# First attention lot projected in plain fp32, with the rounding and the low parts of all weights made later

### Which function is being tuned?

```python
# linear attention with a gate
qkv  = (x @ w_qkv).reshape(b, t, 3, H, D);  q, k, v = qkv[:, :, 0], qkv[:, :, 1], qkv[:, :, 2]
gate = sigmoid((x @ w_gate).reshape(b, t, H, D))
q, k = elu(q) + 1.0, elu(k) + 1.0
k_cum = cumsum(k, axis=1)
kv    = cumsum(k[..., None, :] * v[..., :, None], axis=1)
out   = einsum('bthj,bthij->bthi', q, kv) / (einsum('bthj,bthj->bth', q, k_cum)[..., None] + 1e-06)
x = layernorm(x + (out * gate).reshape(b, t, H * D) @ w_out)
# feed-forward, two experts for each token, chosen by the token itself
h   = mod(x[:, :2].sum(axis=1).astype(int32), E);  sel = stack([h, mod(h + 1, E)], axis=1)
acc = sum over e of any(sel == e) / 2 * (maximum(x @ W1[e] + b1[e], 0) @ W2[e] + b2[e])
x = layernorm(x + acc)
```

### What was edited?

The first lot is projected by one fp32 matmul where there were three in fp32r, from the loaded weights and from a plain turned copy of `x` (`xt_whole`). Values of the first lot go to the banks `ps_o`, and its gates are made after keys are turned and scores are made. GpSimd rounds six blocks and ScalarE only blocks 0 and 1. VectorE makes the low parts of 2, 3, 5 and 7 ahead of unit 0, those of 0 and 1 behind unit 0, and those of 4 and 6 behind unit 1. GpSimd's spreading of `b2` moves behind one more half round. TensorE turns the identity six times while it waits for `x` and three times after turning `x`.

```diff
+        xt_whole = xt_all[:, 0:3, :].rearrange("p t d -> p (t d)").rearrange("p (b d) -> p b d", b=B)
-        W_ORDER = (0, 1, 4, 6, 2, 3, 5, 7)
+        ROUNDED = (2, 3, 5, 7, 4, 6)
 # GpSimd
-            for i in (4, 6, 5, 7):
-                pool.wait_ge(w_in[i], 16)
-                nc.gpsimd.tensor_copy(w_hi[:, i, :], w_full[:, i, :]).then_inc(w_hi_vg_ready, 1)
+            for i in ROUNDED:
+                pool.wait_ge(w_in[i], 32 if i < GROUPS else 16)
+                nc.gpsimd.tensor_copy(w_hi[:, i, :], w_full[:, i, :]).then_inc(w_hi_late_ready, 1)
...
             half(0, 0)
+            half(0, 1)
             pool.wait_ge(b2_in, 16)
...
-            half(0, 1)
             half(1, 0)
 # ScalarE
             for f in range(LOT):
                 exps(0, f)
-                if f % 2:
-                    weights(2 + f // 2)
             act.wait_ge(ones_set, 2)
             for b in range(B):
-                values(0, 0, b)
+                values(0, 0, b, ps_o[b])
+            keys(0)
             for b in range(B):
                 gates(0, 0, b)
-            keys(0)
 # VectorE
+            dve.wait_ge(pe_xt, 1)
+            nc.vector.tensor_copy(xt_whole[:, :, 0:P], turned).then_inc(xt_first, 1)
+            nc.vector.tensor_copy(xt_whole[:, :, again], turned[:, :, 0:HD]).then_inc(xt_first, 1)
             split_hi(0)
             split_lo(0)
-            low_weights(0)
-            low_weights(1)
             rows(0, 0, 0)
             rows(0, 0, 1)
-            low_weights(4)
             rows(0, 0, 2)
-            low_weights(6)
+            low_weights(2)
             rows(0, 0, 3)
-            low_weights(2)
             low_weights(3)
             dve.wait_ge(causal_set, 1)
+            mask(0, 0)
             low_weights(5)
             low_weights(7)
-            mask(0, 0)
...
                 for g, b in ROUND:
                     unit(r, g, b)
+                    if r == 0 and g == 0:
+                        low_weights((0, 4)[b])
+                        low_weights((1, 6)[b])
 # TensorE, inside unit
                 if m == 0:
+                    pe.wait_ge(w_ready, 4 if b else 2)
+                if m == 1:
                     pe.wait_ge(w_ready, 8 if b else 6)
 # TensorE, the first lot
+            def project_first(f):
+                pe.wait_ge(w_in[f // 2], 32)
+                pe.wait_ge(xt_first, 1 if f < 2 else 2)
+                if f >= 2:
+                    pe.wait_ge(exp_done, f - 1)
+                for part in range(2):
+                    turned = HD if part and f >= 2 else 0
+                    cols = slice(256 * part + P * (f % 2), 256 * part + P * (f % 2) + P)
+                    last = nc.tensor.matmul(ps_p[f % 2][:, 256 * part:256 * part + 256].rearrange("p (b t) -> p b t", b=B),
+                                            w_full[:, f // 2, cols], xt_whole[:, :, turned:turned + P], start=True, stop=True)
+                last.then_inc(pe_qk, 1)
+            def warm(count):
+                for i in range(count):
+                    nc.tensor.transpose(ps_t[:, 0:P], ident[:], ident[:])
             pe.wait_ge(consts, 1)
+            warm(6)
             turn_x(0)
+            warm(3)
             for f in range(LOT):
-                pe.wait_ge(w_ready, f // 2 + 1)
-                project_qk(0, 0, 0, f)
-            pe.wait_ge(w_ready, 3)
+                project_first(f)
+            pe.wait_ge(w_in[4], 16)
             for b in range(B):
-                project_v(0, 0, b)
-            pe.wait_ge(w_ready, 4)
-            for b in range(B):
-                project_gate(0, 0, b)
-            pe.wait_ge(wo_in, 16)
+                for swap in range(2):
+                    cols = slice(256 * swap, 256 * swap + 256)
+                    last = nc.tensor.matmul(ps_o[b][:, cols], xt_whole[:, b, HD * swap:HD * swap + P], w_full[:, 4, cols],
+                                            start=True, stop=True)
+                last.then_inc(pe_v, 1)
             turn_k(0, 0, 0, 0)
             scores(0, 0)
+            pe.wait_ge(w_in[6], 16)
+            for b in range(B):
+                pe.wait_ge(exp_done, 3 + b)
+                nc.tensor.matmul(ps_p[b][:, 0:512], xt_whole[:, b, 0:P], w_full[:, 6, :], start=True, stop=True).then_inc(pe_g, 1)
```

More of the change, by code:

```diff
@@ L266, in build @@
         filled = sem("filled")
-        w_hi_ready, w_hi_vg_ready = sem("w_hi_ready"), sem("w_hi_vg_ready")
+        w_hi_ready, w_hi_late_ready = sem("w_hi_ready"), sem("w_hi_late_ready")
         w_ready = sem("w_ready")
-        pe_xt, xt_half, xt_ready = sem("pe_xt"), sem("xt_half"), sem("xt_ready")
+        pe_xt, xt_half, xt_ready, xt_first = sem("pe_xt"), sem("xt_half"), sem("xt_ready"), sem("xt_first")
         pe_qk, exp_done, qk_ready = sem("pe_qk"), sem("exp_done"), sem("qk_ready")
@@ L580, in exps, with values @@
                 nc.scalar.activation(relu[f % 2][:], ps_p[f % 2][:], ACT.Relu).then_inc(exp_done, 1)
-            def values(lot, g, b):
+            def values(lot, g, b, bank=None):
                 act.wait_ge(pe_v, 2 * lot + b + 1)
                 nc.scalar.activation(v1[b][:, 8 * g:8 * g + 8, 0:HD],
-                                     ps_p[b][:].rearrange("p (h d) -> p h d", d=HD), ACT.Copy).then_inc(v_ready, 1)
+                                     (ps_p[b] if bank is None else bank)[:, :].rearrange("p (h d) -> p h d", d=HD),
+                                     ACT.Copy).then_inc(v_ready, 1)
             def gates(lot, g, b):
@@ L1027, in low_weights @@
             def low_weights(i):
-                dve.wait_ge(*((w_hi_ready, i + 1) if i < GROUPS else (w_hi_vg_ready, (4, 6, 5, 7).index(i) + 1)))
+                dve.wait_ge(*((w_hi_ready, i + 1) if i < 2 else (w_hi_late_ready, ROUNDED.index(i) + 1)))
                 nc.vector.tensor_tensor(w_lo[:, i, :], w_full[:, i, :], w_hi[:, i, :].bitcast(F32), ALU.subtract).then_inc(w_ready, 1)
@@ L1264, in project_qk @@
                     pe.wait_ge(exp_done, i - 1)
-                if f == 0 and g == 0:
+                if f == 0 and (g == 0 or r == 0):
                     pe.wait_ge(xt_ready, r + 1)
@@ L1436, in unit @@
                         rank(m - 3, u + 1)
+                    if m == 2:
+                        pe.wait_ge(wo_in, 16)
                     if m >= 2:
@@ L1532, in sum_biases @@
                                         start=True, stop=True).then_inc(bias_made, 1)
+            def project_first(f):
[12 more added lines that the diff above has]
+                    nc.tensor.transpose(ps_t[:, 0:P], ident[:], ident[:])
             pe.wait_ge(consts, 1)
+            warm(6)
             turn_x(0)
+            warm(3)
             for f in range(LOT):
-                pe.wait_ge(w_ready, f // 2 + 1)
-                project_qk(0, 0, 0, f)
-            pe.wait_ge(w_ready, 3)
+                project_first(f)
+            pe.wait_ge(w_in[4], 16)
             for b in range(B):
-                project_v(0, 0, b)
-            pe.wait_ge(w_ready, 4)
-            for b in range(B):
-                project_gate(0, 0, b)
-            pe.wait_ge(wo_in, 16)
+                for swap in range(2):
[3 more added lines that the diff above has]
+                last.then_inc(pe_v, 1)
             turn_k(0, 0, 0, 0)
             scores(0, 0)
+            pe.wait_ge(w_in[6], 16)
+            for b in range(B):
+                pe.wait_ge(exp_done, 3 + b)
+                nc.tensor.matmul(ps_p[b][:, 0:512], xt_whole[:, b, 0:P], w_full[:, 6, :], start=True, stop=True).then_inc(pe_g, 1)
             pe.wait_ge(ktok_ready, 1)
-            pe.wait_ge(v_ready, 1)
+            pe.wait_ge(v_ready, 2)
             sum_kv(0, 0, 0, True).then_inc(pe_kv_first, 1)
```

### What did one profiled run look like?

The page is one execution under the profiler, slowest core; times in us unless marked ns, Lnnn a source line. Parts: engine busy times, 40 slices in busy tenths (PEclk is TensorE's granted clock), DMA queues, the critical chain, the costliest instruction groups (busy, mean ns, idle before and its releaser), DMA issues.

```text
span 324.5 us, 14527 instructions
## 1 busy us (share of the span) xinstructions
PE 305.0 (94%) x5853; PEld 285.1 (88%) x5853; DVE 234.8 (72%) x818; ACT 197.8 (61%) x459; POOL 124.2 (38%) x181
## 2 busy tenths in 40 slices
PE   3999999999999999999999999999999999999960
PEld 2789899989999998999999999997899889999950
DVE  3866668777887876887787787879778457777650
ACT  3956756655665566657646665665649877766610
POOL 2717111313233132322313233134652636764543
PEclk9999999999999999999999999999999999999995
DMA  6999500100010010001001000000100100110000
GB/s 200 324 322 397 202 8 8 31 8 20 3 36 18 4 37 3 20 2 34 21 4 34 4 18 14 12 18 18 29 19 27 43 10 25 34 44 16 27 17 16
DMA packets 11696, 17.30 MB, mean 53 GB/s; under 512 B 1488, under 2 KB 7792, under 8 KB 11120
## 3 DMA queue, kind: packets, MB, share of 16 engines
q1 hardware_dynamic: 10096, 13.22, 12.8%
q0 software_dynamic: 1536, 3.17, 3.2%
HBM read 10.05 MB, written 6.33 MB: 50 GB/s over the span
## 4 chain that ended last, share of the span: by engine, by line
PE 89%; DVE 2%; issue 2%; POOL 2%; ACT 1%; DMA 1%; POOLq 0%; SPq 0%; DVEq 0%
PE ps_p L1255 30%; PE ps_p L1487 9%; PE ps_m L1404 9%; PE ps_o L1507 9%; PE ps_o L1321 6%; PE ps_o L1334 5%; PE ps_s L1298 5%; PE ps_t L1398 4%; PE ps_t L1310 4%; PE ps_t L1350 2%; PE ps_m L1350 2%; POOL rstd L546 1%; DMA w_full<-in_L_attn_w_qkv_dram 1%; PE ps_s L1249 1%; DVE expo L1187 1%
## 5 line engine op out<-in xcount | busy, mean ns | idle before, releaser
L450 POOL TENSOR_TENSOR og<-num,rden 128x512 f32<-128x512 f32 x32 | 33.6, 1049 | 126.5 <-DVE num L793 126.5
L579 ACT ACTIVATE expo<-ps_p 128x512 f32<-128x512 f32 x64 | 38.5, 601 | 52.1 <-PE ps_p L1255 52.1
L766 DVE SCALAR_TENSOR_TENSOR qk<-expo,relu 128x512 f32<-128x512 f32 x64 | 44.1, 706 | 16.1 <-ACT relu L580 15.8
L1255 PE MATMUL ps_p<-xt_hi,w_hi 128*128 128x256 f32 x128 | 40.2, 314 | 2.2 <-DVE w_lo L1030 2.2
L1487 PE MATMUL ps_p<-xt_all,w_now 128*128 (+1 forms) x312 | 41.1, 276 | 0.6 <-ACT xt_all L661 0.6
L580 ACT ACTIVATE relu<-ps_p 128x512 f32<-128x512 f32 x64 | 38.8, 606 | 0.0
L1487 PEld LDWEIGHTS ps_p<-xt_all,w_now 128*128 128x128 f32 x312 | 37.9, 192 | 0.8 <-ACT w_now L654 0.8
L1255 PE MATMUL ps_p<-xt_lo,w_hi 128*128 128x256 f32 x128 | 36.8, 287 | 0.0
L1255 PE MATMUL ps_p<-xt_hi,w_lo 128*128 128x256 f32 x128 | 36.7, 287 | 0.0
L585 ACT ACTIVATE v<-ps_p 128x512 f32<-128x512 f32 x32 | 19.2, 600 | 25.0 <-PE ps_p L1255 23.2
L1255 PE MATMUL ps_p<-w_hi,xt_hi 128*128 128x256 f32 (+1 forms) x96 | 33.5, 349 | 0.7 <-ACT relu L580 0.5
(11 more groups left out here) (210 smaller groups left out, 835.7 us busy)
## 6 DMA issues: line engine op xcount, KB each, us to landing
lots<-rows_all SPq DMA_DIRECT2D x4, 1032.0 KB, 10.6
w_tab<-in_L_ffn_W_dram SPq DMA_DIRECT2D x1, 2048.0 KB, 10.3
x_in<-in_L_attn_x_dram SPq DMA_DIRECT2D x8, 128.0 KB, 2.9
w_full<-in_L_attn_w_qkv_dram SPq DMA_DIRECT2D x8, 128.0 KB, 3.1
x_res<-in_L_attn_x_dram SPq DMA_DIRECT2D x16, 64.0 KB, 1.9
w_full<-in_L_attn_w_qkv_dram SPq DMA_DIRECT2D x2, 256.0 KB, 4.4
w_full<-in_L_attn_w_gate_dram SPq DMA_DIRECT2D x2, 256.0 KB, 4.7
wo<-in_L_attn_w_out_dram SPq DMA_DIRECT2D x1, 512.0 KB, 5.6
```

Of the source, the lines that this page charges most:

```text
L450: nc.gpsimd.tensor_tensor(og[:], num[:], rden[:].broadcast_to([P, 2 * LOT, HD]), ALU.mult).then_inc(og_ready, 1)
L579: nc.scalar.activation(expo[f % 2][:], ps_p[f % 2][:], ACT.Exp)
L766: nc.vector.scalar_tensor_tensor(qk[:, LOT * g + f, :, :, :].rearrange("p a b t -> p (a b t)"), expo[f % 2][:], 1.0, relu[f % 2][:], ALU.m ...
L1255: last = nc.tensor.matmul(dst, lhs, rhs, start=(i == 0), stop=(i == 2))
```

### What were the times without the change?

| | |
|---|---|
| median of 3 runs | 326.16 us |
| profiled execution, its own time | 326.48 us |
| its span, first to last instruction | 324.5 us |
| mean granted TensorE clock | 0.988 |
| TensorE (PE) busy | 305.0 us, 94% |
| VectorE (DVE) busy | 234.8 us, 72% |
| ScalarE (ACT) busy | 197.8 us, 61% |
| GpSimd (POOL) busy | 124.2 us, 38% |
| chain that ended last | PE 89%, DVE 2%, issue 2%, POOL 2%, ACT 1%, DMA 1% |
| exponential of a product's bank, ACT, 128x512 | 601 ns mean, 64 times |
| relu of the same bank, ACT | 606 ns mean, 64 times |

### What was expected?

TensorE was taken to set the pace from unit 0 on. Opening unit 0 earlier gains 2.2 us, two pairs of low parts give back 1.1, net 1.1 us: 325.0 us, range 323.6 to 326.4 us.

### What happened to the run time?

The kernel now needs 0.6% more time.

The changed kernel took 327.91 us (median of 12 runs, 326.76 to 330.21); the kernel before took 326.70 us in its 12 runs (325.05 to 327.33). The ratio is 1.006, with a 95% interval of 1.0041 to 1.0079: slower by 0.6%.

A forecast was written before the change was run, and what follows sets the result against it.

The forecast's parts named there:

- two pairs of low parts: VectorE, behind units 0 and 1: each pair takes 1.24 us against 0.69 us of slack, losing about 0.55 us.
- the step from the start to the end: From unit 0 on: TensorE sets the pace, so a gain must come from opening unit 0 earlier and survive the first units.
- The first product would start near 4.6 us: Start of the first lot: rounding and low part leave the path, so the first product starts 1.4 us sooner than 5.98.
- Unit 0 would open near 15.2 us, 2.2 us sooner: Second lot's first product: opens near 15.2 us instead of 17.40, from the earlier start, gates covering a wait, and faster matmuls.
- a low part that was priced at 0.62 us: VectorE: one low part of a weight block takes 0.62 us, a pair 1.24 us.
- the turned identity: TensorE, ahead of the first product: turning the identity brings the faster matmuls from near 9.6 us to about 5 or 6.
- Net gain 1.1 us: Whole kernel: 2.2 us from opening unit 0 sooner, less 1.1 us lost at the two pairs.
- The strongest way to a slower kernel: First units: slow matmuls through two products lose 1.2 us, pairs cost 1.5 us each; 328.2 us; any slower result 0.08.

### Why was the prediction wrong?

The forecast was 325.0 us: 2.2 us won by opening unit 0 earlier, 1.1 us given back by two pairs of low parts on VectorE. The kernel took 327.91 us, 1.2 us more than the 326.70 us of the kernel before.

**The main cause: the change moved TensorE's instructions by 11 places, and with that a refill of its instruction store came too late in the middle of the kernel.** The trace of the changed kernel holds 12,229 records of TensorE, that of the kernel before 12,240; from the second round on the streams are the same, 11 places apart. In both traces of the changed kernel TensorE does nothing for 1.41 us near 181.5 us, inside a string of matmuls that waits for nothing. With 11 empty waits added where TensorE idles anyway, the hole was gone and the kernel took 326.19 us, where the changed kernel had taken 327.91 and, in a second set of runs, 328.98. With 11 instructions taken from the kernel before, and nothing of the change in it but the place of one wait, the same hole appeared at the same matmul and it took 328.04 us (median of 7 runs) against 326.28. The step that failed is the one from the start to the end: the forecast said that TensorE sets the pace from unit 0 on, so that a lead which survives the first units is kept, and it put the stretch behind them at nothing. There a lead of 1.27 us became a lag of 0.5 us.

Why eleven places matter can be followed in the traces. TensorE's instructions arrive as 16,384-byte packets on the instruction queue, 47 or 48 in a run, one for about 256 of its instructions. All 15 holes inside strings of matmuls (starts over 0.35 us apart at the full clock), in the eight traces of this study, stand at the same place of such a block: the number of TensorE's records in front of the first one behind the hole leaves 193 when divided by 256. The packet that matters here came at 174.37 us in the kernel before. The DMA view of the kernel before, 172.7 to 175.4 us, with its queues (packets, MB, share of the engines):

```profile
q1 hardware_dynamic: 135, 0.06, 7.8%
q0 software_dynamic: 30, 0.06, 6.0%
q8 instruction: 1, 0.02, 2.7%
```

and the same view of the changed kernel, 171.4 to 175.4 us, which begins 1.3 us sooner to allow for its lead:

```profile
q1 hardware_dynamic: 370, 0.18, 22.4%
q0 software_dynamic: 32, 0.07, 4.2%
```

No instruction packet: it came at 175.51 us, 2.4 us late after the lead is taken off. In the kernel before the block ends five or six places ahead of a wait of TensorE (for the counts of the routing) that ended at 174.87 us, and TensorE's sequencer, the part that reads its instructions, could read past the block's end while the engine still worked. In the changed kernel that wait stands five or six places ahead of the block's end, and the sequencer is held there until 173.60 us; the packet followed 1.9 us after it. All eight traces agree: in the four with the hole this packet came 1.7 to 2.0 us after the end of that wait, in the four without it 0.5 to 1.1 us ahead of that end. The next packet, 178.49 us before, came at 180.67 us, 3.4 us late with the lead taken off, and the matmul behind the hole started 2.3 us after it. The units' dense part uses up a block in 3.6 us (from 177.79 us to the hole), so a late refill isn't made up. The request itself is not in the trace; that it goes out as the sequencer reads past a block's end is inferred from these times. What added the further 1.0 us to the second packet, and whether the loads and stores of rows in flight lengthened the first one's 1.9 us, isn't shown.

The Trainium skill, "Runtime: NRT & Kernel Launch", section "Instruction fetch mechanics", says that instructions are refilled in 16 KiB blocks of 256 and that the cost of crossing a block is "mostly hidden". The trace agrees: packets of 16,384 bytes and the constant remainder of 193 for the blocks, and in the changed kernel no hole at most crossings and one of 1.41 us.

Step by step:

- *The first product would start near 4.6 us.* It started at 4.39 us. Right.
- *Unit 0 would open near 15.2 us, 2.2 us sooner.* It opened at 16.53 and 16.81 us in two traces, 0.87 and 0.6 us sooner. Mis-sized. First, a low part that was priced at 0.62 us and stands ahead of the last row sum took 1.10 us, and that row sum 1.09 us, while GpSimd was rounding; with the two swapped, so that the row sum came first, keys turned 0.66 us sooner and unit 0 opened at 15.87 us. The other 0.7 us, from there to 15.2, isn't accounted for by any run. The Trainium skill, "SBUF — State Buffer", section "Who interferes with whom", says that a VectorE instruction with two inputs in SBUF contends with a GpSimd instruction that reads SBUF; the trace agrees, with 1.10 us beside the roundings and 0.69 us alone. Second, the turned identity, which should have brought the faster matmuls at 5 or 6 us, brought them at 5.8 and 5.9 us in two traces, but at 6.6 and 8.0 us in two others (the spacing of an fp32 product's records falls there from 0.43 to 0.21 us, the step between 1.2 and 2.4 GHz); at 8.0 us unit 0 opened at 17.51 us.
- *Two pairs of low parts would give back about 0.55 us each, 1.1 us together.* By the copies of the turned keys behind each pair, the lead fell from 0.87 to 0.41 and then to 0.34 us: the first pair cost 0.46 us, the second 0.07 (0.05 to 0.24 in the other traces). Over-priced by half.
- *Net gain 1.1 us.* Freed of the hole, with the 11 empty waits, the changed kernel's ratio to the kernel before is 0.9986, interval 0.9969 to 1.0002: 0.5 us won by the ratio, with anything from 1.0 us to nothing inside the interval, so a gain isn't shown by the times. The trace of the changed kernel shows a lead of 0.34 us behind the two pairs, a third of the forecast. In the trace with the waits, where the faster matmuls came late, the kernel lay 0.64 us behind at that place; it drew level between 36 and 42 us, where the kernel before has a hole and this trace has none.
- *The strongest way to a slower kernel was priced at 328.2 us: late fast matmuls and stretched low parts.* The time came close to that figure by another way, which is luck. The late fast matmuls were seen, and the stretch to 1.1 us too, but in the low parts ahead of unit 0: the first pair behind unit 0 took 1.28 us, unstretched. Both made the start's lead smaller and didn't turn it into a loss in either trace of the changed kernel.

Three things stay open. The runs of the changed kernel fall into one group at 326.8 to 328.0 us (7 of 12) and one at 329.6 to 330.2 us (5), and no trace of the second group was taken: the two traces of the changed kernel are of the fastest run of their sets (326.76 and 327.23 us). With the 11 empty waits all 12 runs lay between 324.70 and 326.92 us, so the second group went with the offset too. With the row sums first there was a second hole, and behind a hole of 1.96 us the granted clock fell to 0.50 for 3.4 us, which together are enough for such steps; that they are what parts the groups is not shown. Why the hole at 139 us came in that run alone isn't settled either, nor why the hole near 35 us stands in two of three traces with the same offset there. And 11 places in the other direction, added to the kernel before, changed its holes near 28, 35 and 72 us but left its time alone (ratio 1.0008), so which offsets are costly can't be told beforehand from these runs.

### What carries over to other kernels?

Where one engine is busy from end to end with some ten thousand unrolled instructions, a change at the start also shifts everything behind it against the blocks in which instructions arrive; look for idle time put down to "issue" inside a string that has no wait, and count the instructions in front of it. Before such a change is judged, run it with a few empty instructions added where the engine idles, and run the old kernel shifted by the same number: here that told a shift worth about 2 to 3 us from a change worth at most 1. And price VectorE work that moves next to GpSimd copies by rows in which both run, not by rows in which VectorE is alone.

### What was not expected of the hardware?

- Behind instruction packets that came late TensorE stood idle for 1.41 us (three traces) and 1.96 us (one); its next matmul started 2.3 us after the packet had started.
- Eleven instructions of two waits each, placed in front of the first matmul, moved it from 1.73 to 2.92 us, although they waited for nothing more than it did: 0.1 us for each.
- An idle stretch of 1.96 us, 1.5 us of work, and then 3.4 us at half the granted clock, in an engine whose granted clock had been 1.00 for 180 us.
- With the identity turned ahead of the work the faster matmuls began at 5.8, 5.9, 6.6 and 8.0 us in four traces whose first matmul was at 1.72 or 1.73 us each time; without it, at 9.6, 10.2 and 10.9 us in three.
